# One ScalarE copy over two PSUM banks for the keys of both heads, in place of a copy for each head

## The diff under test

The wait for head 0's keys and the copy of them are gone. After the wait for both heads' keys, one copy moves 128 partitions x 768 elements out of the two banks and raises `keys_copied`. In a slot where the exponentials stood between the two copies, they now stand ahead of the one copy.

```diff
                 if not (first and c < 1):
                     act.wait_ge(scores_done, jobs(i, c - 1))
-                act.wait_ge(keys_done, (jobs(i, c) - 1) * H + 1)
-                nc.scalar.copy(keys[:, 0, :, :].rearrange("p b f -> p (b f)"), keys_ps[:, 0, 0:ROWS])
                 if not (first and c < 1) and not exp_first and is_full(c - 1):
                     exponentials()
 
                 act.wait_ge(keys_done, jobs(i, c) * H)
-                nc.scalar.copy(keys[:, 1, :, :].rearrange("p b f -> p (b f)"), keys_ps[:, 1, 0:ROWS]).then_inc(keys_copied, 1)
+                nc.scalar.copy(keys[:, :, :, :].rearrange("p h b f -> p h (b f)"),
+                               keys_ps[:, :, 0:ROWS]).then_inc(keys_copied, 1)
                 if not (first and c < 1) and not exp_first and not is_full(c - 1):
                     exponentials()
```

## The program it belongs to

```python
e = emb_table[ids]                                   # 2048 x 24 x 128
att = e
for l in range(3):
    Q = (att @ Wq[l]).reshape(B, F, H, dh)           # H = 2, dh = 64
    K = (att @ Wk[l]).reshape(B, F, H, dh)
    V = (att @ Wv[l]).reshape(B, F, H, dh)
    scores = einsum('bfhd,bghd->bhfg', Q, K)
    out = einsum('bhfg,bghd->bfhd', softmax(scores), V).reshape(B, F, E)
    att = out + att
att_out = att.reshape(B, F * E) @ final_w
h = relu(e.reshape(B, F * E) @ W1 + b1); h = relu(h @ W2 + b2)
y = sigmoid(att_out + sigmoid(h @ W3 + b3))
```

## The kernel as it stood

| what | value |
|---|---|
| median of the timed runs | 1320.56 us |
| span of the profiled execution | 1318.9 us |
| TensorE matmul (PE) | 1305.3 us busy, 99% of the span |
| ScalarE (ACT) | 1171.5 us busy, 89% |
| VectorE (DVE) | 1146.6 us busy, 87% |
| GpSimd (POOL) | 396.3 us busy, 30% |
| chain that ended last | PE 98%, DVE 1% |
| copy of the keys of head 0, L563 | 384 times, mean 473 ns |
| copy of the keys of head 1, L568 | 384 times, mean 481 ns |
| exponentials, L547 | 384 times, mean 365 ns |
| granted TensorE clock, whole span | 1.000 |

### Profiler output for the unedited kernel

The page is one execution under the profiler, slowest core; times in us unless marked ns, Lnnn a source line. Parts: engine busy times, 40 slices in busy tenths (PEclk is TensorE's granted clock), DMA queues, the critical chain, the costliest instruction groups (busy, mean ns, idle before and its releaser), DMA issues.

```text
span 1318.9 us, 63693 instructions
## 1 busy us (share of the span) xinstructions
PE 1305.3 (99%) x24799; PEld 1120.1 (85%) x24799; DVE 1146.6 (87%) x3353; ACT 1171.5 (89%) x3122; POOL 396.3 (30%) x424
## 2 busy tenths in 40 slices
PE   7999999999999999999999999999999999999998
PEld 5888888888888888888888888888888888888886
DVE  4888888898888888888988888888889888888888
ACT  5899889998899998899988999988999889999887
POOL 6422333223333123332133332233321333322300
PEclk9999999999999999999999999999999999999999
DMA  3100000000000000000000000000000000000000
GB/s 80 33 15 16 24 24 24 14 12 22 24 24 19 13 16 24 24 24 14 12 22 24 24 20 12 16 24 24 24 14 12 22 24 24 20 12 16 24 2 3
DMA packets 18103, 26.94 MB, mean 20 GB/s; under 512 B 10240, under 2 KB 11928, under 8 KB 18076
## 3 DMA queue, kind: packets, MB, share of 16 engines
q0 software_dynamic: 12288, 25.19, 7.3%
q1 hardware_dynamic: 5788, 1.37, 0.5%
HBM read 26.53 MB, written 0.01 MB: 20 GB/s over the span
## 4 chain that ended last, share of the span: by engine, by line
PE 98%; DVE 1%; DMA 0%; SPq 0%; issue 0%; ACT 0%; ACTq 0%
PE keys_ps L344 36%; PE values_ps L357 17%; PE out_ps L317 16%; PE scores_ps L331 14%; PE dnn_ps L379 6%; PE turn_ps L303 5%; PE values_ps L364 4%; DMA b_sb<-in_L_rec_b_dram 0%; PE scores_ps L404 0%; PE out_ps L404 0%; PE dnn_ps L422 0%; PE dnn_ps L454 0%; PE turn_ps L447 0%; PE keys_ps L404 0%; DVE logit L826 0%
## 5 line engine op out<-in xcount | busy, mean ns | idle before, releaser
L278 POOL DMA_INDIRECT rows<-in_L_rec_emb_table_dram,ids_now x384 | 387.6, 1009 | 782.8 <-PE turn_ps L303 675.1
L537 ACT COPY blocks<-probsT 32x192 f32<-32x192 f32 x1024 | 357.7, 349 | 46.0 <-DVE probsT L682 37.1
L344 PE MATMUL keys_ps<-high,mT_high 128*128 128x384 f32 x768 | 299.6, 390 | 0.6 <-DVE low L655 0.6
L344 PE MATMUL keys_ps<-high,mT_low 128*128 128x384 f32 x768 | 259.1, 337 | 0.0
L344 PE MATMUL keys_ps<-low,mT_high 128*128 128x384 f32 x768 | 258.9, 337 | 0.0
L317 PE MATMUL out_ps<-blocks,values 128*64 128x96 f32 x4096 | 225.5, 252 | 0.0
L317 PEld LDWEIGHTS out_ps<-blocks,values 128*64 128x64 f32 x4096 | 177.4, 136 | 47.2 <-issue 30.9
L563 ACT COPY keys<-keys_ps 128x384 f32<-128x384 f32 x384 | 181.6, 473 | 12.7 <-PE keys_ps L344 2.4
L568 ACT COPY keys<-keys_ps 128x384 f32<-128x384 f32 x384 | 184.6, 481 | 4.2 <-PE keys_ps L344 0.5
L547 ACT ACTIVATE probs<-centred 128x192 f32<-128x192 f32 x384 | 140.1, 365 | 34.9 <-DVE centred L718 18.4
L517 ACT COPY values<-values_ps 128x512 f32<-128x512 f32 x256 | 153.3, 599 | 14.9 <-PE values_ps L357 14.8
(11 more groups left out here) (110 smaller groups left out, 1839.8 us busy)
## 6 DMA issues: line engine op xcount, KB each, us to landing
rows<-in_L_rec_emb_table_dram,ids_now POOLq DMA_INDIRECT x384
w_sb<-in_L_rec_W_dram SPq DMA_DIRECT2D x1, 384.0 KB
x_int<-in_r_x_dram SPq DMA_DIRECT2D x1, 192.0 KB, 2.7
wq_sb<-in_L_rec_Wq_dram SPq DMA_DIRECT2D x1, 192.0 KB
wk_sb<-in_L_rec_Wk_dram SPq DMA_DIRECT2D x1, 192.0 KB
wv_sb<-in_L_rec_Wv_dram SPq DMA_DIRECT2D x1, 192.0 KB
cst<-consts_dram SPq DMA_DIRECT2D x1, 145.5 KB, 2.5
b_sb<-in_L_rec_b_dram SPq DMA_DIRECT2D x8, 0.1 KB
```

The costliest lines, as they stand in the source:

```text
L278: nc.gpsimd.indirect_dma_start(out=rows[:, s * GPS + k, :], out_offset=None, in_=emb_table, in_offset=bass.IndirectOffsetOnAxis(ap=ids_now ...
L344: last = nc.tensor.matmul(keys_ps[:, h, 0:ROWS], m_part[:, lay, h, :], in_part[:, c % 2, :], start=(n == 0), stop=(n == len(passes) - 1))
L537: last = nc.scalar.copy(blocks[p, b % 3, :, q, :], probsT[p, b % 2, :, 0:F])
```

## Expected

The prediction took TensorE to bound the kernel. TensorE stalls in slots 10, 11 and 0 of about 0.25 us per iteration, over 32 iterations likeliest 8 us (5 to 16), gave 1328.5 us, range 1321.5 to 1336 us.

## Measured

The edit cost 0.62% of the run time.

The kernel with the one copy took 1328.73 us (median, 1328.46 to 1329.12), against 1320.66 us before (the median of four runs by now, in place of three): 8.07 us more, a ratio of 1.0062 with a 95% interval of 1.0048 to 1.0076. The measured time lies inside the predicted range and 0.23 us from the predicted value.

A forecast was written before the change was run, and what follows sets the result against it.

The forecast's parts named there:

- TensorE bounds the kernel, so what ScalarE saves brings nothing: Whole kernel: TensorE is busy 99% of the span, so ScalarE savings cannot shorten the run unless TensorE waits for it.
- In the other slots the one copy was to end when the pair did: Most slots: keys are ready early, one copy of about 0.84 us replaces a 0.86 us pair, no gain or loss.
- The sum for the three slots: Slots 10, 11, 0: late copy uses up 0.3 to 0.36 us slack; loss 0.16 to 0.5 us per iteration, likeliest 0.25.
- hand-over from ScalarE to TensorE: Slots 10, 11, 0: comes on top; TensorE stands still 0.03 to 0.15 us in the first two, 0.1 to 0.2 third.
- Slot 1: Slot 1: exponentials now come ahead of the copy, but its scores have more than 0.5 us to spare.
- The way to a faster kernel: Slots 10, 11, 0: double copy takes about 0.75 us, no scores wait; 1317.5 us; chance 0.07 for faster by over 0.2%.
- relief of TensorE by fewer ScalarE instructions: Whole kernel: fewer ScalarE instructions and waits relieve TensorE a little, part of the faster case of 1317.5 us.

## Review

### Why the prediction was right

**The cause.** The measured loss of 8.07 us comes from three of the twelve pipeline slots of an iteration (10, 11 and 0), those in which ScalarE runs ahead and waits for TensorE's keys. There head 0's keys used to be copied while TensorE was still making head 1's. (A slot holds TensorE's scores of the previous job and then the keys of its own; a job is one layer of one group of samples, and the scores of a job wait for the copy of its keys in the slot before.) The one copy must wait for both, ends some 0.32 us later than the second of two copies did, and TensorE's scores, which had 0.30 to 0.36 us to spare, have to wait. With the two copies put back in these three slots alone the kernel took 1320.8 us (before: 1320.86 us); with the one copy in these three alone it took 1329.47 us.

**TensorE bounds the kernel, so what ScalarE saves brings nothing.** That step held. ScalarE's busy time fell by 39.8 us with no gain. With the one copy in the nine other slots only, ScalarE was busy for 13.3 us less than before (1158.2 against 1171.5 us), and the ratio of times was 1.000 (0.999 to 1.0009).

**In the other slots the one copy was to end when the pair did.** It ends a little sooner, as it takes 0.79 us (mean 794 ns) where 0.84 us had been worked out. The spare time ahead of the scores of jobs 3 to 9 grew by some 0.05 us, which nothing there could use. From the start of the key copy to the start of ScalarE's next instruction it is 0.69 us (median of slots 2 to 9), where it was 0.74 us from the first of the two copies, as in these rows of before and after:

```profile
677.51 0.47 ACT L563 COPY keys<-keys_ps 128x384 f32<-128x384 f32 x1
677.88 0.50 ACT L568 COPY keys<-keys_ps 128x384 f32<-128x384 f32 x1
678.25 0.60 ACT L517 COPY values<-values_ps 128x512 f32<-128x512 f32 x1
```

```profile
681.62 0.79 ACT L566 COPY keys<-keys_ps 128x768 f32<-128x768 f32 x1
682.31 0.60 ACT L517 COPY values<-values_ps 128x512 f32<-128x512 f32 x1
```

So a merge frees some 0.05 us of ScalarE's time there, which fits the 13.3 us for 288 merged copies. The sum of the copies' durations fell by more (61.4 us for 384), since it counts the overlap of the two copies twice.

**The sum for the three slots.** The prediction had the one copy start where the second of the two had started, take 0.84 us, and use up the 0.30 to 0.36 us to spare, with a hand-over from ScalarE to TensorE on top. The mechanism was right; two of the terms were off and made up for each other. The copy is 0.04 us shorter than estimated. The hand-over was an estimate that no row of before stood behind (0.03 to 0.15 us, and about 0.06 us in the likeliest sum); the runs show 0.12 to 0.14 us for the scores of jobs 11 and 0, which lose most, and 0.05 to 0.06 us for those of job 10. By slot the loss was predicted as 0.03 to 0.15 us in each of the first two and 0.1 to 0.2 us in the third. As means over the iterations it was 0.02, 0.08 and 0.16 us: the first just below its range, the others inside. Together that is about 0.26 us per iteration against 0.25 us predicted, and over 32 iterations 8.3 us. That the predicted 1328.5 us came within 0.23 us of the measured time is in part luck: the predicted loss spanned 5 to 16 us, and the two errors nearly cancelled.

**Why the third slot loses most.** In each of the three slots TensorE does the scores of the previous job and then this job's keys, and the copy starts when these are done. From the start of the scores to the start of the copy, through the copy and the hand-over to the next scores, takes 2.75 us in either of the last two slots (1.82 + 0.80 + 0.13 us, and 1.83 + 0.80 + 0.12 us), whatever else TensorE has to do in between. In the kernel before, TensorE's own work set the distance, with 2.67 and 2.60 us. The loss is the difference, so the slot with the least work of TensorE to hide the copy loses most. With the one copy in this slot alone the kernel took 1325.79 us, 4.93 us over the 1320.86 us of before.

**Late start or merging.** With two copies in every slot, but the first of them also held back until both heads' keys were there, the kernel took 1335.1 us. The late start alone costs 14.2 us, and the merged copy, 0.05 to 0.06 us shorter than the late pair, gives 6.4 us of that back (1335.1 against 1328.73 us).

**Slot 1.** Its exponentials now stand ahead of the copy. The prediction gave its scores more than 0.5 us to spare; that fits the 0.74 us of before, and 0.44 us of it is left. The new order costs nothing, as the run with this order and the two copies back in the three waiting slots shows (1320.8 us).

**The way to a faster kernel** that the prediction named was a pair that takes only about 0.75 us, so that no scores wait for the one copy, and relief of TensorE by fewer ScalarE instructions. The one copy took 0.80 us in the three slots. The relief did not show either: with the one copy in the nine other slots alone, ScalarE had 288 instructions fewer and the time was 1320.8 against 1320.86 us.

The Trainium skill says in "Perfetto Trace Analysis", section "Optimizing Scalar/DVE Operations", that grouping operations can improve throughput where the engine is saturated, and that breaking up instructions may let work end sooner where ScalarE or VectorE is not saturated but causes bubbles on other engines. The trace agrees with the second: ScalarE was busy for 89% of the span, and the split copy saved TensorE 8 us in the three waiting slots. On the first, no run here has a saturated ScalarE; below saturation the grouping gained nothing in the nine other slots.

The same page, section "Identifying the Most-Contended Engine", says that matmul busy time is not a good measure of how close a kernel is to roofline, as pipelined TensorE instructions look smaller in the trace. The traces agree that it misleads: TensorE's share was 99% in both kernels, and more than half of the added time (4.5 of 7.9 us) was put down to it as busy time with the same 24799 instructions.

### What to carry to other kernels

A copy that is split by producer lets the first part overlap with the making of the second. Before merging, find the slots where the copying engine waits for the producer; there the merged copy ends later by nearly what the first part took (0.32 us here, where the two copies start 0.36 us apart), and what counts is whether the consumer has that much to spare. In a software pipeline this differs from slot to slot, so choose the form by slot, and don't read a gain from the busy time of an engine that is not the bound.

### What the runs showed of the hardware that had not been expected

- One ScalarE copy of 128x768 fp32 out of two PSUM banks took 0.78 to 0.82 us (mean 0.794); two back-to-back copies of 128x384 took 0.84 to 0.87 us from start to end. Joining them freed only some 0.05 us of ScalarE's time (the next instruction started 0.69 in place of 0.74 us after the first start, by the median).
- Where the scores had to wait for the copy, those of jobs 11 and 0 started 0.12 to 0.14 us after its end, but those of job 10 only 0.05 to 0.06 us. The latter holds even where job 10 clearly waits: with both copies late its period is 2.74 against 2.67 us, and the gap is 0.06 us. Why the hand-over is shorter there stays open.
